# A graph recurrent cell, turned so that nodes lie on partitions and its biases come from a product

## The chip, the cores and the metric

The kernel runs on one core of a Trainium2 chip. The metric is the time of one execution on the device in microseconds (us), the median of several runs. Engines are TensorE (PE, its weight loads PEld), VectorE (DVE), ScalarE (ACT), GpSimd (POOL) and SyncE (SP); each works through its own list of instructions in order, and semaphores tie the lists together.

## What is computed

x is 64 graphs of 128 nodes with 128 features. h is relu of the layer norm of x. Three things are made of h per graph: a two-layer convolution over the nodes (`x_conv`, 1 and 17 taps, batch norms, a residual), messages summed over neighbours with weights from a three-dimensional embedding and the adjacency (`x_nmp`), and a gated recurrent cell on both:

```python
x_in = jnp.concatenate([x_conv, x_nmp], axis=-1)
gi = x_in @ w_ih.T + b_ih
gh = x @ w_hh.T + b_hh                    # x is h here
r = jax.nn.sigmoid(gi_r + gh_r)
z = jax.nn.sigmoid(gi_z + gh_z)
nn_ = jnp.tanh(gi_n + r * gh_n)
return (1.0 - z) * nn_ + z * x            # added to the block's input
```

Each of gi and gh has three parts of 128 columns (r, z, n). The sigmoids are computed as half of a tanh of half the argument plus a half.

## The kernel before

The 64 graphs go through in eight pairs (s = 0 to 7; NP = 8) of two halves (k = 0, 1) of four graphs each (GB = 4). Features lie on partitions: h, the convolution's result and the messages' sum are tiles of 128 features x 512 columns a half, with the four graphs interleaved, so that column 4n + b is node n of graph b (`by_graph` picks one graph, every fourth column). So that products keep float32's precision at the float32r rate, every operand is split into a high and a low part (`h_hi`, `h_lo`, `nmp_hi`, `conv_hi`, `w_hi` and so on), and `split_product` (L1130 to L1135) makes three products of each pair: high times high, high weights times low data, low weights times high data.

The loop is software-pipelined by hand: in `iteration(s)` TensorE makes the convolution of pair s (`conv2_product`), and in between the transposes, first convolution, messages, distances and aggregation of pair t = s + 1 (`h_transposes` L1175, `conv1`, `messages`, `dist_transposes` L1216, `distances` L1228, `aggregate` L1237). After the convolution's last product comes the recurrent cell of pair s, `gru_products` (L1250): per half 27 products of 512 columns, whose stationary operand is a 128 x 128 matrix of `w_hi` or `w_lo` and whose moving operand is the half's data. They go to four PSUM banks, one each for r, z, gh_n and gi_n. ScalarE adds the biases as per-partition vectors (`gru_b`) while it evaluates tanh (`gate_r` L511, `gate_z` L517, `gate_n` L522, `hh_n_half` L505), and VectorE does five elementwise steps of 512 columns a half (L829 to L853). The cell's result is then still features x nodes. Transposes bring it back to nodes x features in the middle of the next iteration (`out_transposes` L1301, called at L1435, between `dist_transposes` and `distances`), and VectorE adds the input (`result`, L858); SP stores it. The very last half does this with plain matmuls against the identity and its negative (`last_transposes`, L1310 and L1313), which add the two terms in PSUM.

ScalarE also copies the transposed distance factors out of PSUM (`dist_sides_out`, L472 and L475), writes the normalized x of pair s + 2 (`x_normed`, L410), and the high parts of the first convolution's result (`a1_high_sums` L454, `a1_high_phases` L460), whose low parts VectorE makes (L715, L720). GpSimd computes 1/sqrt of the variance of each pair (`norm_rstd`, L349). The order of every engine's list is written out by hand (`first_pair`, `second_pair`, `iteration`).

## Time and profile before

| | |
|---|---|
| median of 3 runs | 313.12 us (313.08 to 313.12) |
| profiled execution, first to last instruction (span) | 312.4 us |
| PE busy | 294.6 us (94%), 2030 matmuls |
| PEld busy | 268.2 us (86%) |
| DVE busy | 257.0 us (82%) |
| ACT busy | 179.8 us (58%) |
| POOL busy | 25.9 us (8%) |
| mean granted TensorE clock | 0.992 |

The span is the profiled execution's own time; the runs' median lies 0.7 us above it. Matmuls overlap, so the modelled duration of one is longer than the distance from its start to the next start; in a dense stretch that distance is what one costs. Busy shares are over the whole span. The first 60 us hold the preparation of the weights and the first pair, and the last 9 us the end of the last half.

### The profile page before, as it was taken

What the parts mean: (1) busy time and instruction counts of PE and PEld (TensorE: products, weight loads), DVE (VectorE), ACT (ScalarE), POOL (GpSimd) and SP (SyncE); (2) the same over time, 40 slices, a digit from 0 to 9 for tenths busy, and PEclk for the clock granted to TensorE, in tenths of its full rate; (3) what the DMA queues carried; (4) which work ended last, traced back from release to release, by engine and by line L of the source; (5) the groups of instructions that cost most, each with busy time, mean ns of one, the idle gap of its engine ahead of it and who ended that gap; (6) DMA issues with size and microseconds to landing.
All of it is one profiled execution on the core that took longest, in us unless ns stands there. A gap on an engine that the chain in (4) does not pass through costs nothing.

```text
span 312.4 us, 5842 instructions
## 1 busy us (share of the span) xinstructions
PE 294.6 (94%) x2030; PEld 268.2 (86%) x2030; DVE 257.0 (82%) x621; ACT 179.8 (58%) x330; POOL 25.9 (8%) x36
## 2 busy tenths in 40 slices
PE   6978679899899999999999999999999999999985
PEld 6877668699898999889998999899988999899864
DVE  6699997998999898978897789969897888755362
ACT  1676493799339851895449751994269554530340
POOL 7200300400002000200020000200020000100000
PEclk9999999999999999999999999999999999999996
DMA  6990049276057303930095106730292001001101
GB/s 187 254 206 4 1 123 218 66 150 121 2 132 168 106 3 86 192 111 17 2 216 132 58 3 136 165 105 2 52 213 74 0 21 49 3 0 39 31 13 54
DMA packets 28320, 27.45 MB, mean 88 GB/s; under 512 B 2532, under 2 KB 19956, under 8 KB 28164
## 3 DMA queue, kind: packets, MB, share of 16 engines
q1 hardware_dynamic: 27272, 26.62, 36.7%
q0 software_dynamic: 160, 0.07, 0.5%
q10 hardware_dynamic: 860, 0.40, 0.4%
q8 instruction: 16, 0.26, 0.4%
q14 instruction: 12, 0.10, 0.1%
HBM read 22.88 MB, written 4.19 MB: 87 GB/s over the span
## 4 chain that ended last, share of the span: by engine, by line
PE 79%; issue 8%; DVE 5%; DMA 3%; ACT 2%; SPq 1%; POOL 1%; DVEq 0%; POOLq 0%
PE bank L1131 21%; PE bank L1133 21%; PE bank L1132 21%; PE bank L1243 4%; PE bank L1212 3%; PE bank L1186 2%; PE bank L1301 2%; SPq L278 1%; DMA place<-in_x 1%; DMA edge_m<-in_L_gnn_conv_w 1%; PE bank L1233 1%; PE bank L1353 1%; ACT x_norm L410 1%; POOL rstd L349 1%; PE bank L1310 1%
## 5 line engine op out<-in xcount | busy, mean ns | idle before, releaser
L1131 PE MATMUL bank<-a_hi,w_hi 128*128 128x248 f32 (+2 forms) x328 | 93.8, 286 | 6.2 <-DVE w_lo L872 3.6
L1133 PE MATMUL bank<-a_hi,w_lo 128*128 128x248 f32 (+2 forms) x328 | 91.1, 278 | 0.0
L1132 PE MATMUL bank<-a_lo,w_hi 128*128 128x248 f32 (+2 forms) x328 | 91.0, 278 | 0.0
L1131 PEld LDWEIGHTS bank<-a_hi,w_hi 128*128 128x128 f32 x328 | 61.9, 189 | 8.0 <-issue 5.2
L1132 PEld LDWEIGHTS bank<-a_lo,w_hi 128*128 128x128 f32 x328 | 62.0, 189 | 0.6
L1133 PEld LDWEIGHTS bank<-a_hi,w_lo 128*128 128x128 f32 x328 | 61.8, 188 | 0.0
L349 POOL TENSOR_TENSOR rstd<-var_eps,halves 128x8 f32<-128x8 f32 (+1 forms) x9 | 14.1, 1569 | 199.9 <-DVE var_eps L681 199.9
L1131 PE MATMUL bank<-h_hi,w_hi 128*128 128x512 f32 x64 | 27.2, 425 | 0.7 <-ACT h_hi L437 0.6
L485 ACT ACTIVATE nmp_hi<-bank 128x512 fp32r<-128x512 f32 x16 | 9.5, 592 | 28.7 <-PE bank L1243 28.7
L1132 PE MATMUL bank<-h_lo,w_hi 128*128 128x512 f32 x64 | 25.4, 396 | 0.0
L1133 PE MATMUL bank<-h_hi,w_lo 128*128 128x512 f32 x64 | 25.3, 396 | 0.0
L448 ACT ACTIVATE a_f<-bank,bn_shift,bn_scale 128x512 f32<-128x512 f32 x16 | 12.4, 777 | 21.1 <-PE bank L1133 20.8
L498 ACT ACTIVATE conv_hi<-place 128x512 fp32r<-128x512 f32 x16 | 9.3, 624 | 25.1 <-DVE place L816 25.1
L829 DVE SCALAR_TENSOR_TENSOR place<-place 128x512 f32<-128x512 f32 (+1 forms) x17 | 11.1, 657 | 12.7 <-ACT place L511 12.6
L816 DVE SCALAR_TENSOR_TENSOR place<-bank,bn_scale,place 128x256 f32<-128x256 f32 x32 | 14.0, 478 | 8.9 <-PE bank L1133 8.7
L1133 PE MATMUL bank<-nmp_hi,w_lo 128*128 128x512 f32 x48 | 18.9, 394 | 0.0
L1132 PE MATMUL bank<-nmp_lo,w_hi 128*128 128x512 f32 x48 | 18.9, 393 | 0.0
L1131 PE MATMUL bank<-conv_hi,w_hi 128*128 128x512 f32 x48 | 18.8, 391 | 0.0
L1131 PE MATMUL bank<-nmp_hi,w_hi 128*128 128x512 f32 x48 | 18.8, 391 | 0.0
L1133 PE MATMUL bank<-conv_hi,w_lo 128*128 128x512 f32 x48 | 18.7, 390 | 0.0
L1132 PE MATMUL bank<-conv_lo,w_hi 128*128 128x512 f32 x48 | 18.7, 390 | 0.0
L511 ACT ACTIVATE place<-bank,gru_b 128x512 f32<-128x512 f32 (+1 forms) x17 | 11.2, 664 | 10.5 <-PE bank L1133 9.8
(157 smaller groups left out, 662.0 us busy)
## 6 DMA issues: line engine op xcount, KB each, us to landing
adj_in<-in_adj SPq DMA_DIRECT2D x64, 256.0 KB, 6.2
place<-in_x SPq DMA_DIRECT2D x32, 64.0 KB, 2.4
out<-x_slot SPq DMA_DIRECT2D x32, 64.0 KB
out<-place SPq DMA_DIRECT2D x30, 64.0 KB
x_slot<-in_x SPq DMA_DIRECT2D x28, 64.0 KB, 2.3
place<-in_L_gnn_conv_w SPq DMA_DIRECT2D x1, 1088.0 KB, 7.7
place<-in_L_gnn_w_ih SPq DMA_DIRECT2D x1, 384.0 KB, 5.9
x_slot<-in_x ACTq DMA_DIRECT2D x4, 64.0 KB, 2.3
```

Of the source, the lines that this page charges most:

```text
L349: pool.tensor_tensor(rstd[:, graphs], var_eps[:, graphs], halves[:, graphs], ALU.pow).then_inc(rstd_ready, 1)
L448: act.activation(a1_f[:, 0:4, k, blocks(0, VN)], conv1_bank(t, k)[:, :].rearrange("p (r w) -> p r w", r=4), ACT.Relu, bias=bn_shift[:, 0:1 ...
L485: act.activation(nmp_hi[t % 2][:, half(k)], nmp_bank(t, k)[:, :], ACT.Copy).then_inc(nmphi_ready, 1)
L498: act.activation(conv_hi[:, half(k)], conv_f[:, half(k)], ACT.Relu).then_inc(convhi_ready, 1)
L511: act.activation(part_of(t_r, cols), part_of(bank[B_R][:, :], cols), ACT.Tanh, bias=gru_b[:, 0:1], scale=0.5).then_inc(tr_ready, 1)
L816: dve.scalar_tensor_tensor(to, product, bn_scale[:, 1:2], rest, ALU.mult, ALU.add).then_inc(convf_ready, 1)
L829: dve.scalar_tensor_tensor(part_of(n_buf, cols), part_of(t_r, cols), 1.0, part_of(hh_n, cols), ALU.add, ALU.mult).then_inc(hn_ready, 1)
L1131: pe.matmul(out, w_hi[:, mat, :], hi, start=start, stop=False)
L1132: pe.matmul(out, w_hi[:, mat, :], lo, start=False, stop=False)
L1133: final = pe.matmul(out, w_lo[:, mat, :], hi, start=False, stop=stop)
L1212: m = pe.matmul(bank[banks[c]][:, (b - b0) * MS:(b - b0 + 1) * MS], h_g[b // GB][:, b % GB * N:(b % GB + 1) * N], w_ms[:, :], start=True, ...
L1243: m = pe.matmul(by_graph(nmp_bank(t, k))[:, b], ms_b[:, k * GB + b, 0:D], edge_m[k][:, b * N:(b + 1) * N], start=True, stop=True)
```

## The change

The recurrent cell is turned round: a graph's 128 nodes are the stationary operand (`by_graph(h_hi)` and the like), and three weight matrices side by side are the moving one, 384 columns. One PSUM bank holds one graph: columns n, r, z and gh_n, 128 each. Per graph there are nine products of 384 columns (three each from h, from the messages' sum and from the convolution), and ahead of them one bf16 product of 512 columns with `start=True` that writes the biases: its stationary operand has ones in rows 0, 32 and 64, and its moving operand holds the bias row in three bf16 parts there. GpSimd makes those parts at the start (`gate_biases` reads them), from four loads that SP issues and that spread the bias vectors over the partitions. The per-partition bias vectors, and the four VectorE steps and two GpSimd loads that made them, go.

The result has nodes on partitions, as x has, so the transposes and `last_transposes` go. Gates are evaluated in units of two graphs (256 columns; one tanh for r and z together); the last two graphs of all are units of their own. h is needed with nodes on partitions too: ScalarE computes it again from x (`h_nodes`, eight passes a pair), for which `rstd` and `norm_bias` are kept in three copies. Graphs 4 to 7 of a pair use the banks of graphs 0 to 3 again, except in the last pair. The orders of ScalarE and VectorE around the cell, the banks of the messages and distances, and the place of the two aggregations (now both between graph 3 and graph 4) change with it.

```diff
+        gate_bias = sb("gate_bias", [N, GC])
+        hidden_bias = sb("hidden_bias", [N, 2 * D])
+        bias_parts = sb("bias_parts", [N, GC], BF16)
+        part_rows = sb("part_rows", [N, N], BF16)
...
+        UNITS = [slice(0, 2), slice(2, 4), slice(4, 6), slice(6, 8)]
+        LAST_UNITS = UNITS[:3] + [slice(6, 7), slice(7, 8)]
+        def units(s):
+            return LAST_UNITS if s == NP - 1 else UNITS
+        def unit_count(s, u):
+            return len(UNITS) * s + u + 1
+        def before_unit(s, u):
+            return unit_count(s, u - 2) if u < 4 else unit_count(s, 1)
+        def slots(s, u):
+            first = units(s)[u].start % GB
+            return slice(first, first + units(s)[u].stop - units(s)[u].start)
+        def gate_bank(s, b):
+            if s == NP - 1 and b >= GB:
+                return (B_F0, B_F1, B_R, B_Z)[b - GB]
+            return (B_R, B_Z, B_HN, B_N)[b % GB]
...
+            sp.dma_start(gate_bias[:, N_COL:N_COL + D], b_ih[2 * D:3 * D].partition_broadcast(N)).then_inc(gate_bias_in, 16)
+            sp.dma_start(gate_bias[:, RZ_COL:HN_COL], b_ih[0:2 * D].partition_broadcast(N)).then_inc(gate_bias_in, 16)
+            sp.dma_start(gate_bias[:, HN_COL:GC], b_hh[2 * D:3 * D].partition_broadcast(N)).then_inc(gate_bias_in, 16)
+            sp.dma_start(hidden_bias[:, :], b_hh[0:2 * D].partition_broadcast(N)).then_inc(gate_bias_in, 16)
...
+            pool.wait_ge(gate_bias_in, 16 * 4)
+            pool.tensor_tensor(gate_bias[:, RZ_COL:HN_COL], gate_bias[:, RZ_COL:HN_COL], hidden_bias[:, :], ALU.add
+                               ).then_inc(bias_chain, 1)
+            pool.memset(part_rows[:, :], 0.0).then_inc(bias_chain, 1)
+            pool.wait_ge(bias_chain, 2)
+            for part in range(3):
+                pool.memset(part_rows[part * QUAD:part * QUAD + 1, :], 1.0).then_inc(bias_chain, 1)
+            pool.wait_ge(bias_chain, 5)
+            pool.tensor_copy(bias_parts[:, :], gate_bias[:, :]).then_inc(bias_chain, 1)
+            pool.wait_ge(bias_chain, 6)
+            pool.tensor_tensor(gate_bias[:, :], gate_bias[:, :], bias_parts[:, :], ALU.subtract).then_inc(bias_chain, 1)
+            pool.wait_ge(bias_chain, 7)
+            for part in (1, 2):
+                rows = slice(part * QUAD, (part + 1) * QUAD)
+                pool.tensor_copy(bias_parts[rows, :], gate_bias[rows, :]).then_inc(bias_chain, 1)
+            pool.wait_ge(bias_chain, 9)
+            pool.tensor_tensor(gate_bias[rows, :], gate_bias[rows, :], bias_parts[rows, :], ALU.subtract
+                               ).then_inc(bias_chain, 1)
+            pool.wait_ge(bias_chain, 10)
+            pool.tensor_copy(bias_parts[rows, :], gate_bias[rows, :]).then_inc(gate_bias_ready, 1)
+            pool.wait_ge(gate_bias_ready, 1)
...
+            def h_nodes(s, k):
+                if s == 0:
+                    act.wait_ge(w_lo_ready, splits_until("b"))
+                act.wait_ge(nbias_ready, s + 2 if s else k + 1)
+                if s > 0:
+                    act.wait_ge(y_ready, unit_count(s - 1, 2 * k + 1))
+                for b in range(k * GB, (k + 1) * GB):
+                    act.activation(h_rows[:, b, :], x_slots[s % 4][:, b, :], ACT.Relu, bias=norm_bias[s % 3][:, b:b + 1],
+                                   scale=rstd[s % 3][:, b:b + 1]).then_inc(nodes_ready, 1)
...
+            def gates_rz(s, u):
+                act.wait_ge(gru_done, unit_count(s, u))
+                wait(act, zn_ready, before_unit(s, u))
+                act.activation(t_rz[:, slots(s, u), :], gate_cols(s, u, RZ_COL, HN_COL), ACT.Tanh, scale=0.5
+                               ).then_inc(rz_ready, 1)
...
+                if s + 2 < NP:
+                    x_normed(s + 2, 0)
+                gates_rz(s, 0)
+                gates_rz(s, 1)
+                gate_n(s, 0)
+                if ahead:
+                    nmp_high(t, 0)
+                gate_n(s, 1)
                 if ahead:
                     nmp_high(t, 1)
-                gates(s)
+                if s + 2 < NP:
+                    x_normed(s + 2, 1)
+                gates_rz(s, 2)
+                gate_n(s, 2)
...
+            def n_hidden(s, u):
+                dve.wait_ge(rz_ready, unit_count(s, u))
+                wait(dve, y_ready, before_unit(s, u))
+                dve.scalar_tensor_tensor(n_buf[:, slots(s, u), :], t_rz[:, slots(s, u), 0:D], 1.0,
+                                         gate_cols(s, u, HN_COL, GC), ALU.add, ALU.mult).then_inc(hn_ready, 1)
+            def n_argument(s, u):
+                dve.wait_ge(hn_ready, unit_count(s, u))
+                hidden = n_buf[:, slots(s, u), :]
+                dve.scalar_tensor_tensor(hidden, hidden, 0.5, gate_cols(s, u, N_COL, N_COL + D), ALU.mult, ALU.add
+                                         ).then_inc(npre_ready, 1)
...
+            def z_times_h(s, u):
+                graphs = units(s)[u]
+                dve.wait_ge(rz_ready, unit_count(s, u))
+                dve.wait_ge(nodes_ready, PB * s + graphs.stop)
+                rows = h_rows[:, graphs, :]
+                dve.scalar_tensor_tensor(rows, t_rz[:, slots(s, u), D:2 * D], 1.0, rows, ALU.add, ALU.mult
+                                         ).then_inc(zh_ready, 1)
+            def add_x(s, u):
+                graphs = units(s)[u]
+                dve.wait_ge(zh_ready, unit_count(s, u))
+                rows = h_rows[:, graphs, :]
+                dve.scalar_tensor_tensor(rows, rows, 0.5, x_slots[s % 4][:, graphs, :], ALU.mult, ALU.add
+                                         ).then_inc(zx_ready, 1)
...
+            def result(s, u):
+                graphs = units(s)[u]
+                dve.wait_ge(zn_ready, unit_count(s, u))
+                dve.wait_ge(zx_ready, unit_count(s, u))
+                dve.scalar_tensor_tensor(x_slots[s % 4][:, graphs, :], n_buf[:, slots(s, u), :], -0.5, h_rows[:, graphs, :],
+                                         ALU.mult, ALU.add).then_inc(y_ready, 1)
...
+                gates(s)
+                if ahead:
+                    nmp_low(t, 0)
+                n_side(s, 0)
+                if ahead:
                     nmp_low(t, 1)
-                gates(s)
+                n_side(s, 1)
+                n_gate_in(s, 2)
+                z_side(s, 2)
+                n_side(s, 2)
...
+            def gate_product(out, mat, hi, lo, b, stop, done=None):
+                high, low = by_graph(hi)[:, b], by_graph(lo)[:, b]
+                w_high, w_low = (w[:, mat:mat + 3, :].rearrange("i m o -> i (m o)") for w in (w_hi, w_lo))
+                pe.matmul(out, high, w_high, start=False, stop=False)
+                pe.matmul(out, high, w_low, start=False, stop=False)
+                final = pe.matmul(out, low, w_high, start=False, stop=stop)
+                if done is not None:
+                    final.then_inc(done, 1)
...
+            def gate_biases(s, b):
+                if s == 0 and b == 0:
+                    pe.wait_ge(gate_bias_ready, 1)
+                if s == NP - 1 and GB <= b < GB + 2:
+                    pe.wait_ge(nmplo_ready, 2 * s + 2)
+                elif s == NP - 1 and b >= GB:
+                    pe.wait_ge(npre_ready, unit_count(s, 0))
+                elif b >= GB:
+                    pe.wait_ge(npre_ready, unit_count(s, (b - GB) // 2))
+                elif s == 0:
+                    if b < 2:
+                        pe.wait_ge(edge_ready, 2)
+                    else:
+                        pe.wait_ge(nmplo_ready, b - 1)
+                else:
+                    pe.wait_ge(npre_ready, unit_count(s - 1, 2 + b // 2))
+                    if s + 1 < NP and b < 2:
+                        pe.wait_ge(edge_ready, 2 * (s + 1) + b + 1)
+                    if s + 1 < NP and b == 2:
+                        pe.wait_ge(msb_ready, 3 * (s + 1) + 3)
+                pe.matmul(bank[gate_bank(s, b)][:, :], part_rows[:, :], bias_parts[:, :], start=True, stop=False)
...
+            def gru_hidden(s, graphs):
                 p = s % 2
                 for b in graphs:
+                    k, at = b // GB, bank[gate_bank(s, b)]
+                    gate_biases(s, b)
+                    gate_product(at[:, RZ_COL:GC], HH, h_hi[p][:, half(k)], h_lo[p][:, half(k)], b % GB, False)
+                    pe.wait_ge(nmplo_ready, 2 * s + k + 1)
+                    i = nmp_half(s, k)
+                    gate_product(at[:, N_COL:HN_COL], IH + 3, nmp_hi[i][:, :], nmp_lo[i][:, :], b % GB, False)
+            def gru_conv(s, graphs):
                 for b in graphs:
+                    k = b // GB
+                    pe.wait_ge(convhi_ready, 2 * s + k + 1)
+                    pe.wait_ge(convlo_ready, 2 * s + k + 1)
+                    gate_product(bank[gate_bank(s, b)][:, N_COL:HN_COL], IH, conv_hi[:, half(k)], conv_lo[:, half(k)], b % GB,
+                                 True, gru_done if b + 1 in [g.stop for g in units(s)] else None)
+            def gru_unit(s, u):
+                for b in range(units(s)[u].start, units(s)[u].stop):
+                    gru_hidden(s, (b,))
+                    gru_conv(s, (b,))
...
-                out_transposes(s - 1, 0, OUT_BANKS[0])
-                out_transposes(s - 1, 1, OUT_BANKS[1])
...
+                gru_hidden(s, range(GB))
+                gru_conv(s, range(GB))
+                if ahead:
                     aggregate(t, 0)
-                    gru_products(s, 0, lambda: aggregate(t, 1))
-                else:
-                    gru_products(s, 0)
-                gru_products(s, 1)
+                    aggregate(t, 1)
+                for u in range(2, len(units(s))):
+                    gru_unit(s, u)
```

## Rows read from the trace of the kernel before

**Rows 1.** The page: DMA busy tenths in 40 slices, and the chain by engine.
```profile
DMA  6990049276057303930095106730292001001101
...
PE 79%; issue 8%; DVE 5%; DMA 3%; ACT 2%; SPq 1%; POOL 1%; DVEq 0%; POOLq 0%
```

**Rows 2.** Busy time by stretch: us, each engine (instructions), granted clock, DMA share, GB/s.
```profile
206.83:241.10 34.27, 34.27 (x245) 31.57 (x244) 29.44 (x70) 21.41 (x40) 1.99 (x2) 1.00 0.38 86
304.70:307.60 2.90, 2.86 (x12) 2.89 (x13) 1.51 (x5) 0.21 (x1) 0.00 (x0) 1.00 0.18 53
```

**Rows 3.** Matmuls of one steady pair in order: start us, us, line, output<-inputs, shapes.
```profile
184.38 1.14 PE L1301 MATMUL bank<-ident,place 128*128 128x128 f32 x8
185.28 0.36 PE L1131 MATMUL bank<-a_hi,w_hi 128*128 128x256 f32 x1
...
186.42 0.62 PE L1233 MATMUL bank<-dist_rT,dist_lT 128*128 128x128 bf16 x8
186.85 0.36 PE L1131 MATMUL bank<-a_hi,w_hi 128*128 128x240 f32 x1
...
192.42 1.05 PE L1243 MATMUL bank<-edge_m,ms_b 128*128 128x128 f32 x8
193.23 0.48 PE L1131 MATMUL bank<-h_hi,w_hi 128*128 128x512 f32 x1
...
206.43 0.39 PE L1133 MATMUL bank<-conv_hi,w_lo 128*128 128x512 f32 x1
206.66 1.03 PE L1186 MATMUL bank<-ident,x_norm 128*128 128x128 f32 x8
```

**Rows 4.** Weight loads by form: count | busy us, mean ns | idle before.
```profile
L1243 PEld LDWEIGHTS bank<-edge_m,ms_b 128*128 128x128 f32 x128 | 15.8, 191 | 1.5 <-issue 0.9
...
L1131 PEld LDWEIGHTS bank<-h_hi,w_hi 128*128 128x128 f32 x64 | 12.1, 189 | 2.5 <-ACT h_hi L437 0.7 <-issue 0.3
...
L1186 PEld LDWEIGHTS bank<-ident,x_norm 128*128 128x128 f32 x64 | 8.1, 150 | 0.7
...
L1301 PEld LDWEIGHTS bank<-ident,place 128*128 128x128 f32 x60 | 7.9, 210 | 0.1
...
L1310 PEld LDWEIGHTS bank<-ident,place 128*128 128x128 f32 x8 | 2.0, 327 | 1.7 <-issue 1.7
```

**Rows 5.** Timeline of the end: TensorE's last products and the last result on VectorE.
```profile
303.07 0.40 PE L1133 MATMUL bank<-conv_hi,w_lo 128*128 128x512 f32 x1
...
305.75 1.10 PE L1313 MATMUL bank<-edge_m,place 128*128 128x128 f32 x4
306.68 1.10 PE L1310 MATMUL bank<-ident,place 128*128 128x128 f32 x4
...
308.85 0.29 DVE L865 SCALAR_TENSOR_TENSOR place<-bank,place 128x128 f32<-128x128 f32 x1 [0.18 <-PE bank L1313]
```

**Rows 6.** Timeline of the same steady pair: ScalarE, then VectorE.
```profile
185.11 0.38 ACT L475 ACTIVATE dist_rT<-bank 128x256 bf16<-128x256 bf16 x1
...
197.69 1.04 ACT L460 ACTIVATE a_hi<-a_f 128x1024 fp32r<-128x1024 f32 x1
...
200.82 1.65 ACT L410 ACTIVATE x_norm<-place,norm_bias,rstd 128x128 f32<-128x128 f32 x4
...
199.27 1.22 DVE L720 TENSOR_TENSOR a_lo<-a_f,a_hi 128x1024 fp32r<-128x1024 f32 x1
```

**Rows 7.** Groups by form: a 256-column step of VectorE, a 512-column tanh of ScalarE.
```profile
L829 DVE SCALAR_TENSOR_TENSOR place<-place 128x256 f32<-128x256 f32 x2 | 0.8, 426 | 0.5 <-ACT place L511 0.5
...
L517 ACT ACTIVATE place<-bank,gru_b 128x512 f32<-128x512 f32 x15 | 10.4, 690 | 0.0
```

**Rows 8.** GpSimd in order of time: a cast, pair 1's rstd, a late step.
```profile
1.57 0.29 POOL L342 CAST ident_b<-ident 128x128 bf16<-128x128 f32 x1
...
33.28 2.16 POOL L349 TENSOR_TENSOR rstd<-var_eps,halves 128x8 f32<-128x8 f32 x1 [17.86 <-DVE var_eps L681]
...
265.11 1.76 POOL L370 TENSOR_SCALAR edge_m<-ident 128x128 f32<-128x128 f32 x1 [33.78 <-PE bank L1243]
```

More of the change, by code:

```diff
@@ L109, in gnn_block @@
         conv_f = placed(PC)
-        t_r, t_z, hh_n, n_buf = (placed(GC) for _ in range(4))
-        z_h = [placed(GC) for _ in range(2)]
+        t_rz = placed(2 * GC).rearrange("n (g c) -> n g c", c=2 * D)
+        n_buf = placed(GC).rearrange("n (g d) -> n g d", d=D)
+        h_rows = placed(PC).rearrange("n (b d) -> n b d", d=D)
         later[0] = GRU_AT + 9 * D - 2 * PC
@@ L127, in gnn_block @@
         var_eps = sb("var_eps", [N, PB])
-        rstd = sb("rstd", [N, PB])
-        norm_bias = sb("norm_bias", [N, PB])
+        rstd = [sb(f"rstd{i}", [N, PB]) for i in range(3)]
+        norm_bias = [sb(f"norm_bias{i}", [N, PB]) for i in range(3)]
         x_norm = sb("x_norm", [N, PB, D])
@@ L147, in gnn_block @@
         dist_rT = sb("dist_rT", [128, 2, N], BF16)
-        nmp_hi = [sb(f"nmp_hi{p}", [D, PC], F32R) for p in range(2)]
-        nmp_lo = [sb(f"nmp_lo{p}", [D, PC], F32R) for p in range(2)]
+        nmp_hi, nmp_lo = ([sb(f"nmp_{part}{i}", [D, GC], F32R) for i in range(3)] for part in ("hi", "lo"))
         conv_hi = sb("conv_hi", [D, PC], F32R)
         conv_lo = sb("conv_lo", [D, PC], F32R)
-        bank = [ctx.enter_context(nc.psum_tensor(f"bank{k}", [128, GC], F32)) for k in range(8)]
+        banks = [ctx.enter_context(nc.psum_tensor(f"banks{k}", [128, 2 * GC], F32)) for k in range(4)]
+        bank = [banks[k // 2][:, k % 2 * GC:(k % 2 + 1) * GC] for k in range(8)]
         B_CA, B_CB, B_R, B_Z, B_HN, B_N, B_F0, B_F1 = range(8)
@@ L210, in y_rows, with gate_cols, nmp_half @@
             return out[s * PB + b].rearrange("(v r) d -> r v d", r=4)
-        END_PARTS = [(i, slice(i * GC // 2, (i + 1) * GC // 2)) for i in range(2)]
-        def part_of(ap, cols):
-            if cols == slice(0, GC):
-                return ap
-            first = cols.start * GB // GC
-            return ap.rearrange("p (n b) -> p n b", b=GB)[:, :, first:first + GB // 2]
+        UNITS = [slice(0, 2), slice(2, 4), slice(4, 6), slice(6, 8)]
[13 more added lines that the diff above has]
+            return (B_R, B_Z, B_HN, B_N)[b % GB]
+        def gate_cols(s, u, first, last):
+            graphs = units(s)[u]
+            b = gate_bank(s, graphs.start)
+            if graphs.stop - graphs.start == 1:
+                return bank[b][:, first:last].unsqueeze(1)
+            return banks[b // 2][:, :].rearrange("n (g c) -> n g c", g=2)[:, :, first:last]
+        def nmp_half(t, k):
+            return 0 if k == 0 else 1 + t % 2
         def by_graph(ap):
-            return ap[:, :].rearrange("p (n b) -> p b n", b=GB)
+            return ap.rearrange("p (n b) -> p b n", b=GB)
         def blocks(first, last):
@@ L326, in _ @@
                 iteration(s)
-            for b in (*range(GB), GB, GB + 2):
-                sp.wait_ge(y_ready, 2 * NP - 1 + max(0, b - GB + 1))
+            for b in (0, 1, 2, 3, 4, 6):
+                sp.wait_ge(y_ready, unit_count(NP - 1, b // 2))
                 store_y(NP - 1, b)
@@ L484, in nmp_high @@
                 act.wait_ge(nmp_done, 2 * t + k + 1)
[L485 removed]
+                act.activation(nmp_hi[nmp_half(t, k)][:, :], nmp_bank(t, k)[:, :], ACT.Copy).then_inc(nmphi_ready, 1)
             def g_scaled(s):
@@ L1113, in _ @@
                 iteration(s)
-            first, second = END_PARTS
-            end = (NP - 1, 1)
-            result(NP - 1, 0, END_OUT_BANKS[0])
-            n_hidden(*end, *first)
-            n_hidden(*end, *second)
-            n_argument(*end, *first)
-            n_argument(*end, *second)
-            z_times_h(*end, *first)
-            z_times_n(*end, *first)
-            z_times_h(*end, *second)
-            z_times_n(*end, *second)
-            for b in range(GB):
-                last_result(b)
+            last = NP - 1
+            n_gate_in(last, 3)
+            z_side(last, 3)
+            n_gate_in(last, 4)
+            z_side(last, 4)
+            n_side(last, 3)
+            n_side(last, 4)
         @block.tensor
@@ L1338, in gru_transposes @@
                 if i == 2:
-                    pe.wait_ge(edge_ready, 2)
+                    pe.wait_ge(hhi_ready, 4)
+                    pe.wait_ge(hg_ready, 4)
                 natural = [hh_nat[:, gate, :] for gate in range(3)]
-                natural += [ih_nat[:, gate, part * D:(part + 1) * D] for gate in range(3) for part in range(2)]
+                natural += [ih_nat[:, gate, part * D:(part + 1) * D] for part in range(2) for gate in (2, 0, 1)]
                 for k in range(3):
```

357 lines of the change are left out of this document (110 added, 247 removed).

## The prediction, made before the changed kernel ran

> **What bounds the kernel now.** I read the page's chain first: 79% of the span is matmul [rows 1]. The table of stretches then shows why. From about 104 us each pair of four-graph halves takes 34.27 us, and TensorE is busy for all of it, at the granted clock 1.00 (the 2.4 GHz level), while VectorE is busy 29.44 and ScalarE 21.41 us [rows 2]. Six pairs look like this or nearly so. So in the middle a microsecond of TensorE is a microsecond of the kernel; before about 60 us VectorE, ScalarE and one GpSimd step set the pace, and at the end a chain after the last product does. In the list of matmuls of one pair [rows 3] a start-to-start distance counts, not the modelled duration: a 512-column product every 0.23 us (206.43 to 206.66), a 128-column bf16 one every 0.054 (0.43 us for eight, 186.42 to 186.85). The recurrent cell, 54 products and one aggregation of 0.81 us, runs from 193.23 to 206.66, so the 54 take 13.43 - 0.81 = 12.62 us.
>
> **The products, part by part.** Per graph the change makes nine products of 384 columns, 72 per pair; 72 x 384 and 54 x 512 are the same number of columns. By columns alone one costs between 0.160 (384 at the bf16 rate) and 0.172 us (three quarters of 0.23): 11.5 to 12.4 us a pair.
>
> But the operands change places. The stationary one was a contiguous matrix of w_hi or w_lo; now it is one graph's 128 nodes out of h_hi, nmp_hi or conv_hi, where four graphs are interleaved, so that each element lies 16 bytes behind the last. The trace has such loads in two places. Output transposes read z_h this way: 210 ns a load against 150 ns for contiguous x_norm [rows 4]. The closing matmuls L1310 and L1313 read theirs so too: 327 ns for L1310 against 191 ns for the contiguous aggregation [rows 4], and they start every 0.2325 us (four from 305.75 to 306.68 [rows 5]) where eight contiguous ones take 0.81 [rows 3], at the granted clock 1.00 [rows 2]. So the strided load, not the columns, paces them. Which of the two does the new load resemble? Contiguous, a load for these products takes 189 ns, as that of the plain matmul (191) and not as that of the transpose (150). I therefore take 0.2325 us for a strided load and, as it is longer than 384 columns, for the product. The other end is a load that hides behind the columns: 0.172. The Trainium skill (SBUF — State Buffer, section Door 1: The DMA port swizzle) says that a read which enters a new 16-byte line with every access pays a penalty; the rows on L1310 agree.
>
> The bias product comes on top: 512 bf16 columns, from 4 x 0.054 = 0.215 to 0.23 us; I take 0.22. Its own stationary matrix is contiguous. Before it the last product needs only its columns (0.172), behind it the next strided load outlasts it (0.2325). A graph then costs 8 x 0.2325 + 0.172 + 0.2325 = 2.26 us, a pair 18.1: +5.5 against 12.62. With hidden loads a pair costs 72 x 0.172 + 8 x 0.22 = 14.1: +1.5.
>
> Gone from TensorE are eight output transposes, 0.90 us (184.38 to 185.28), and what the first product behind such a switch takes longer (0.48 at 193.23 against 0.39 at 206.43, both of 512 columns [rows 3]): -0.99 in all. They lay between the distance transposes and the distance products, where they hid ScalarE's copies: these end at 185.49 [rows 6], the products start at 186.42, so 0.93 of cover loses 0.99: +0.1.
>
> Steady pair: 5.5 - 0.99 + 0.1 = +4.6; six of them +27.7.
>
> **The other engines.** VectorE gets 24 steps of 256 columns a pair at 0.43 us for twelve of 512, which by its rows for 256 columns (0.43 [rows 7]) and 1024 (1.22 [rows 6]) take 0.69: 10.3 for 8.3 us. ScalarE gets eight relu passes over x (four take 1.65 [rows 6]), four two-gate tanh and four shorter ones for eight 512-column steps of 0.69 [rows 7]: at most +3.5. With 29.44 and 21.41 before, both stay under the new 39 us of a pair. Their order matters in one place. Graphs 4 and 5 need the banks of graphs 0 and 1, which are free after ScalarE's tanh and two VectorE steps. ScalarE's second a_hi copy ends 6.3 us after the last convolution product (192.42 to 198.73 [rows 6]); the change puts four x_norm passes (1.65) ahead of that tanh (0.69 [rows 7]), and two dependent VectorE steps take 0.95, so the banks are free at 6.3 + 1.65 + 0.69 + 0.95 = 9.6 us. VectorE's own a_lo work, to 200.49, is no later, and conv_lo, which stands before that work's two steps, is done by about 197.8: 5.4 us after 192.42, while the first convolution product of the cell is asked for after four graphs' other products, at 6.3. With strided loads TensorE gets there after four graphs, 9.0, and two aggregations, 1.6: at 10.6, no wait. With hidden loads it gets there at 8.7 and waits 0.9.
>
> **First pair.** Same products, no transposes removed: +5.5. The second half of x_norm for pair 2 now stands on ScalarE behind a copy of the first aggregation's result, so the transposes wait for a copy and 1.65 us with 0.8 of the second aggregation as cover: +1.3. Together +6.8.
>
> **Start.** GpSimd gets a chain of seven wide elementwise steps (256 and 512 columns) and four memsets that splits the bias in three, ahead of the rstd step of pair 1, which is on the chain of waits at 33.28 [rows 8]. Its four loads queue on SP behind the first adjacency blocks, and loading goes on to the third or fourth slice of 7.8 us [rows 1]: I put their landing at 27 us. GpSimd's full-width rows are far apart: 0.29 us for 128 columns early on, 1.76 us for 128 columns late, beside a busy VectorE [rows 8]. Seven steps at the first price end by 30 and cost nothing; at the second price they end at 40 and cost 6.7. VectorE is busy without a gap from 27 to 46 us, so I stand nearer the second: +4.5. Four small VectorE steps and two GpSimd DMA issues that go are under 0.5 us, and the four SP issues stand before a wait for VectorE: nothing.
>
> **Last pair and end.** Products +5.5, transposes -0.99 and, of the previous half, -0.5: +4.0. Behind the last product (its end 303.47) the last result came at 309.14, 5.67 us later [rows 5]. Now a 256-column tanh (0.49), then eight dependent or queued 128-column VectorE steps at 0.29 with their hand-overs, some 2.8: 3.3 us. That is -2.4, and what follows the last result stays.
>
> **Sum.** 27.7 + 6.8 + 4.5 + 4.0 - 2.4 = +40.6. The profiled span is 312.4 us and the median of the runs 313.12, so 0.7 lies around the span and stays: 313.1 + 40.6 = 353.7; I say 354.
>
> **Rivals.** *The loads hide.* If the products load as the transposes did (eight strided ones in 0.90 us, 0.113 each), 0.172 holds. Steady pairs cost 1.5 - 0.99 + 0.1 = +0.6, and five of them wait 0.9 for the bank: 6 x 0.6 + 5 x 0.9 = +8.1. The first pair costs 1.5 and about 4.0 of waits: TensorE is then done with the cell some 3.5 us sooner, and ScalarE's x_norm, behind three tanh steps that wait for VectorE, is not; the start 4.5; the last pair 0; the end -2.4. +15.7: 329. For it stands the transpose row, against it that 189 equals 191 and not 150. The Trainium skill (TensorE: Matmul & The Clock Gate, section LDWEIGHTS (loading the stationary operand)) has load time follow the number of columns alone, 128/1.2 GHz = 107 ns as its estimate; by that rule this rival is what happens, and the rows on L1310, 0.2325 for the same 128 columns, disagree. Without the waits and with a start that costs nothing the same case gives 6 x 0.6 + 1.5 - 2.4 = +2.7, 316.
>
> *Faster.* If 384 columns go at the bf16 rate (0.160), a pair is 72 x 0.160 + 8 x 0.215 = 13.2, +0.6, and with the transposes gone each steady pair gains 0.37 and the last 0.9. With no wait at the bank, +0.6 in the first pair, no cost at the start and -2.4 at the end: -2.2 + 0.6 - 0.9 - 2.4 = -4.9, 308. It decides itself where a product is under 0.165 and the bank is free before 8.7 us. The 0.23 for 512 columns, not 0.215, speaks against it, and so does the order on ScalarE.
>
> **Chances.** Strided loads set the pace 0.60, with a range of their own of 345 to 361 (the start 0 to 7, a load 0.22 to 0.24); loads hide, 316 to 336, 0.30; something between (a load of about 0.2) 0.05; faster or level 0.05. What a measurement can tell from no change is about 0.2%, 0.6 us: faster 0.04, same 0.02, slower 0.94. The range leaves out the lowest part of the second case and the highest of the first: 321 to 360.
>
> **What would show it.** In the new profile the starts of the 384-column products lie 0.23 us apart (right) or 0.17 (the rival), their load rows near 320 ns or near 190. A steady pair takes 38.9 us, or 35.8 with an idle TensorE ahead of graph 4's bias product. The bias products stand 0.22 to 0.23 from the next start. GpSimd's rstd of pair 1 starts near 38 us, not 33. From the last product's end to the last result there are 3.3 us. The prediction is wrong if the load rows stay near 190 ns, or if a pair takes less than 36 us.

## The result and the profile of the changed kernel

The changed kernel takes 358.9 us (median of 4 runs, 358.27 to 360.11) against 313.1 (312.64 to 313.12) for the kernel before: a ratio of 1.147, with a 95% interval of 1.144 to 1.150. The forecast was 354 in a range of 321 to 360. The profiled execution took 358.27 us, with a span of 356.2.

The table of stretches of the changed kernel (us; busy time and count of each engine; granted clock, DMA share, GB/s), two steady pairs and the last pair:

```profile
121.65:160.84 39.19, 39.18 (x263) 38.07 (x262) 31.17 (x81) 23.20 (x47) 2.39 (x2) 1.00 0.35 81
160.84:200.01 39.17, 39.16 (x264) 38.05 (x262) 31.16 (x81) 23.21 (x47) 2.39 (x2) 1.00 0.34 82
...
317.60:356.20 38.60, 32.38 (x204) 31.41 (x202) 19.10 (x47) 9.92 (x23) 0.00 (x0) 0.96 0.07 21
```

A steady pair went from 34.27 [rows 2] to 39.18 us, and TensorE (first count) is still busy for all of it, at the same granted clock. The second count, weight loads, rose from 31.57 to 38.05: it now fills the pair too. One graph of the cell in TensorE's timeline (start, modelled us):

```profile
190.73 0.38 PE L1321 MATMUL banks<-bias_parts,part_rows 128*128 128x512 bf16 x1
190.75 0.54 PE L1294 MATMUL banks<-w_hi,h_hi 128*128 128x384 f32 x1
191.13 0.40 PE L1295 MATMUL banks<-w_lo,h_hi 128*128 128x384 f32 x1
191.36 0.40 PE L1296 MATMUL banks<-w_hi,h_lo 128*128 128x384 f32 x1
191.60 0.40 PE L1294 MATMUL banks<-w_hi,nmp_hi 128*128 128x384 f32 x1
...
192.77 0.40 PE L1296 MATMUL banks<-w_hi,conv_lo 128*128 128x384 f32 x1
193.01 0.39 PE L1321 MATMUL banks<-bias_parts,part_rows 128*128 128x512 bf16 x1
```

and the loads of the same pair (count, busy us, mean ns, idle before):

```profile
L1172 PEld LDWEIGHTS banks<-a_hi,w_hi 128*128 128x128 f32 x41 | 7.7, 189 | 0.1
L1295 PEld LDWEIGHTS banks<-w_lo,nmp_hi 128*128 128x128 f32 x8 | 2.7, 332 | 0.0
L1321 PEld LDWEIGHTS banks<-bias_parts,part_rows 128*128 128x128 bf16 x8 | 0.8, 96 | 0.6
```

From 191.13 to 192.77 seven starts lie 0.234 us apart, longer than a 512-column product took before (0.23 [rows 3]) although only 384 columns pass. The load of a graph's interleaved nodes takes 332 ns, as L1310 did (327 [rows 4]), and that of a contiguous matrix still 189. A graph costs 193.01 - 190.73 = 2.28 us, a pair 18.2 instead of 12.62.

Stage by stage, with the starts of each pair's transposes or first convolution product as boundaries:

| stage | before, us | after, us | difference | forecast |
|---|---|---|---|---|
| start, to the transposes of pair 1 | 38.9 | 44.0 | +5.0 | +4.5 |
| first pair | 29.5 | 35.0 | +5.5 | +6.8 |
| second pair | 35.4 | 42.5 | +7.1 | +4.6 |
| five steady pairs | 171.4 | 196.0 | +24.6 | +23.1 |
| last pair and end | 37.2 | 38.8 | +1.6 | +1.6 |
| span | 312.4 | 356.2 | +43.8 | +40.6 |

In the second pair TensorE stands idle in four places (the bracket: idle us, and what ended it), where before it stood for 0.18 at the distance transposes and 0.68 at the distances:

```profile
80.45 0.65 PE L1227 MATMUL banks<-ident,x_norm 128*128 128x128 f32 x4 [0.89 <-ACT x_norm L456]
94.24 0.23 PE L1267 MATMUL banks<-ident_b,dist_l 128*128 128x128 bf16 x1 [0.60 <-DVE dist_r L803]
96.75 0.61 PE L1277 MATMUL banks<-dist_rT,dist_lT 128*128 128x128 bf16 x8 [0.67 <-ACT dist_lT L529]
112.37 0.39 PE L1321 MATMUL banks<-bias_parts,part_rows 128*128 128x512 bf16 x1 [0.60 <-DVE place L875]
```

At the start, GpSimd (its last two steps of the bias split, then the rstd of pair 1) and, in the second fence, the first weight transposes on TensorE:

```profile
36.90 0.60 POOL L413 CAST bias_parts<-gate_bias 32x512 bf16<-32x512 f32 x1
38.38 2.11 POOL L375 TENSOR_TENSOR rstd<-var_eps,halves 128x8 f32<-128x8 f32 x1 [0.88 <-DVE var_eps L721]
```

```profile
5.49 0.42 PE L1348 MATMUL banks<-ident,edge_m 128*128 128x128 f32 x1
9.12 0.47 PE L1391 MATMUL banks<-ident,edge_m 128*128 128x128 f32 x1 [3.21 <-DMA edge_m<-in_L_gnn_w_msg]
```

The rstd starts at 38.38 as forecast (33.28 before [rows 8]), but not for the reason forecast: GpSimd was done at 37.5 and then waited 0.88 us for VectorE. And TensorE waited 3.21 us, to 9.12, for the message weights; the issue of that load stands at 3.07 us (3.04 before), and it landed 6.0 us later, not 3.4. So two things that the forecast did not have put VectorE back: its early steps come 2.9 us late, and some of those from 28 to 38 us are stretched. The same lines of VectorE in the changed kernel and, below, in the run without the split of the bias (e5_no_split):

```profile
28.10 0.66 DVE L783 TENSOR_TENSOR emb_rest<-emb,emb_part 128x32 f32<-128x32 f32 x1
...
31.84 2.17 DVE L760 TENSOR_TENSOR a_lo<-a_f,a_hi 128x1024 fp32r<-128x1024 f32 x1
...
34.60 1.22 DVE L922 TENSOR_TENSOR w_lo<-place,w_hi 128x640 fp32r<-128x640 f32 x1
```

```profile
27.26 0.19 DVE L767 TENSOR_TENSOR emb_rest<-emb,emb_part 128x32 f32<-128x32 f32 x1
...
30.25 1.22 DVE L744 TENSOR_TENSOR a_lo<-a_f,a_hi 128x1024 fp32r<-128x1024 f32 x1
...
32.04 0.81 DVE L906 TENSOR_TENSOR w_lo<-place,w_hi 128x640 fp32r<-128x640 f32 x1
```

With 0.29 more in a fourth step the stretch is 0.47 + 0.95 + 0.41 + 0.29 = 2.1 us.

### The profile page after: what moved, and what is told of

It reads as the page before. It is cut to its first block, busy times and chain, and to the rows that moved or that the text cites. A ratio compares the mean times of both kernels' runs of the same rounds, so it can differ in the third digit from the quotient of the medians.

```text
span 356.2 us, 6352 instructions
## 1 busy us (share of the span) xinstructions
PE 333.2 (94%) x2162; PEld 320.3 (90%) x2162; DVE 272.5 (77%) x713; ACT 193.4 (54%) x393; POOL 32.9 (9%) x44
## 4 chain that ended last, share of the span: by engine, by line
PE 73%; issue 12%; DVE 6%; ACT 3%; DMA 2%; POOL 2%; SPq 1%; POOLq 0%; DVEq 0%; ACTq 0%
PE banks L1295 11%; PE banks L1296 11%; PE banks L1294 10%; PE banks L1172 9%; PE banks L1173 9%; PE banks L1174 9%; PE banks L1321 4%; PE banks L1287 3%; PE banks L1255 3%; PE banks L1227 2%; DMA edge_m<-in_L_gnn_w_msg 2%; POOL rstd L375 1%; DVE w_lo L922 1%; ACT x_norm L456 1%; PE banks L1384 1%
## 5 line engine op out<-in xcount | busy, mean ns | idle before, releaser
L1172 PE MATMUL banks<-a_hi,w_hi 128*128 128x248 f32 (+2 forms) x328 | 94.4, 288 | 5.2 <-DVE w_lo L922 2.4
L1173 PE MATMUL banks<-a_lo,w_hi 128*128 128x248 f32 (+2 forms) x328 | 92.3, 282 | 0.0
L1174 PE MATMUL banks<-a_hi,w_lo 128*128 128x248 f32 (+2 forms) x328 | 92.2, 281 | 0.0
L1172 PEld LDWEIGHTS banks<-a_hi,w_hi 128*128 128x128 f32 x328 | 63.2, 193 | 6.8 <-issue 5.0
L1173 PEld LDWEIGHTS banks<-a_lo,w_hi 128*128 128x128 f32 x328 | 63.4, 193 | 0.5
L1174 PEld LDWEIGHTS banks<-a_hi,w_lo 128*128 128x128 f32 x328 | 63.1, 193 | 0.0
L1294 PE MATMUL banks<-w_hi,h_hi 128*128 128x384 f32 x64 | 34.1, 533 | 0.0
L1294 PE MATMUL banks<-w_hi,conv_hi 128*128 128x384 f32 x64 | 25.6, 399 | 0.0
L1295 PE MATMUL banks<-w_lo,nmp_hi 128*128 128x384 f32 x64 | 25.5, 399 | 0.0
L1295 PE MATMUL banks<-w_lo,h_hi 128*128 128x384 f32 x64 | 25.5, 398 | 0.0
```

Source lines behind the costliest of these rows:

```text
L1172: pe.matmul(out, w_hi[:, mat, :], hi, start=start, stop=False)
L1173: pe.matmul(out, w_hi[:, mat, :], lo, start=False, stop=False)
L1174: final = pe.matmul(out, w_lo[:, mat, :], hi, start=False, stop=stop)
L1294: pe.matmul(out, high, w_high, start=False, stop=False)
L1295: pe.matmul(out, high, w_low, start=False, stop=False)
```

## The experiments

Theory: the 16-byte step of the stationary read sets TensorE's pace in the cell, and a new meeting of DMAs and of GpSimd with VectorE makes the start late. Rivals: the columns or the bank set the pace; GpSimd's order sets the start.

**One slice changed (e1_contiguous).**

```
-  high, low = by_graph(hi)[:, b], by_graph(lo)[:, b]
+  high, low = hi[:, b * N:(b + 1) * N], lo[:, b * N:(b + 1) * N]
```

> Edit: the stationary operand of the 72 gate products of a pair is 128 neighbouring columns instead of every fourth one, so its elements lie 4 bytes apart and not 16; instructions, columns, waits and queues stay (the products then take a mixture of nodes of four graphs as one graph, so the output differs). Theory (the 16-byte step of the load sets the pace): the load rows fall from about 325 to about 190 ns, the 384-column products start 0.17 us apart instead of 0.234, a graph costs about 1.75 instead of 2.28 us, and a steady pair 39.19 - 8 x 0.53 = 35.0 us if nothing waits, up to 35.9 if graph 4 then waits for its bank; in all 322 to 333 us. Rival (384 columns of this type, or two groups in one bank, cost 0.234 themselves): load rows and time stay, 355 to 362 us.

Measured: 335.6 us, ratio 1.069 (1.063 to 1.076). The loads take 188 to 201 ns, the products start 0.175 apart, a steady pair takes 35.75 us. The rival falls; the step of the read costs 3.4 us a steady pair. The sum missed by 2.6 us. The second pair gave almost nothing back (41.8 against 42.5): TensorE waited 2.07 us there for x_norm, where the changed kernel had waited 0.89, and 2.50 instead of 0.60 for graph 4's bank.

```profile
111.25 0.39 PE L1321 MATMUL banks<-bias_parts,part_rows 128*128 128x512 bf16 x1 [2.50 <-DVE place L875]
```

**The prices by themselves (e4_probe).** Groups of eight products behind the last one, all alike but for the step of the stationary operand and the columns:

```
+  for b in range(8):
+      pe.matmul(free[:, 0:384], step(src, 4, b), wide[:, 0:384], start=True, stop=True)
...
```

> Edit: behind the last product, groups of eight independent products are added on TensorE, each group with one step of the stationary operand and one count of columns (their results go to a bank that nothing reads). Theory (a stationary read costs by the step in bytes): for float32r and 384 columns the starts lie 0.17 us apart at 4 bytes, 0.234 at 16 and 32 bytes, and about 0.17 to 0.2 at 8 bytes; at 16 bytes 256, 384 and 512 columns all cost 0.234, while at 4 bytes 256 columns cost 0.117; a float32 transpose at 16 bytes stays at 0.113 as in the kernel before, a float32 product at 16 bytes costs 0.2325 a record against 0.105 at 4; bf16 at 8 bytes (step 4) and at 16 (step 8) is longer than at 2. Rival (any step costs the same, or the columns set it): 8, 16 and 32 bytes alike, or 256 columns at 16 bytes near 0.16.

TensorE's timeline of the run (start of each group of eight; L1498 to L1504 have 384 columns at 4, 8, 16 and 32 bytes, L1506 to L1512 256 columns at the same four steps, L1514 512 columns at 16; L1520 and L1522 are transposes at 4 and 16, L1524 and L1526 float32 products of two records each at 4 and 16, L1529 to L1533 bf16 at 2, 8 and 16):

```profile
350.24 1.56 PE L1498 MATMUL banks<-w_hi,h_hi 128*128 128x384 f32 x8
351.64 1.59 PE L1500 MATMUL banks<-w_hi,h_hi 128*128 128x384 f32 x8
353.06 2.03 PE L1502 MATMUL banks<-w_hi,h_hi 128*128 128x384 f32 x8
354.93 2.11 PE L1504 MATMUL banks<-w_hi,h_hi 128*128 128x384 f32 x8
356.88 1.10 PE L1506 MATMUL banks<-w_hi,h_hi 128*128 128x256 f32 x8
357.82 1.13 PE L1508 MATMUL banks<-w_hi,h_hi 128*128 128x256 f32 x8
358.78 2.04 PE L1510 MATMUL banks<-w_hi,h_hi 128*128 128x256 f32 x8
...
362.58 2.17 PE L1514 MATMUL banks<-w_hi,h_hi 128*128 128x512 f32 x8
364.59 1.00 PE L1516 MATMUL banks<-h_hi,w_hi 128*128 128x128 f32 x8
...
366.39 1.06 PE L1520 MATMUL banks<-ident,h_f 128*128 128x128 f32 x8
367.29 1.13 PE L1522 MATMUL banks<-ident,h_f 128*128 128x128 f32 x8
368.25 1.95 PE L1524 MATMUL banks<-ident,h_f 128*128 128x128 f32 x16
370.04 3.90 PE L1526 MATMUL banks<-ident,h_f 128*128 128x128 f32 x16
373.77 0.61 PE L1529 MATMUL banks<-bias_parts,dist_lT 128*128 128x128 bf16 x8
374.22 0.61 PE L1531 MATMUL banks<-bias_parts,dist_lT 128*128 128x128 bf16 x8
```

An eighth of the distance to the next group is a product's price. At 384 columns: 0.175 us at 4 bytes, 0.178 at 8, 0.234 at 16, 0.244 at 32. At 256 columns: 0.118 and 0.120 at 4 and 8 bytes, 0.234 at 16, the same as 384. So at 8 bytes the load stays hidden behind even 256 columns, and at 16 it is the pace for 256 and 384 columns alike; 512 columns at 16 bytes cost 0.251. Float32 products go from 0.112 to 0.233 a record. Transposes with the 16-byte step cost 0.12 against 0.113, and bf16 0.056 at 2 and 8 bytes, where more was expected at 8. The step costs a 4-byte operand of a plain product, at 16 and 32 bytes and not at 8. The Trainium skill (SBUF — State Buffer, section Door 1: The DMA port swizzle) says that two accesses in each 16-byte line are needed for the full rate: the 4-byte products at 8 and 16 bytes agree; the transposes, at 16 bytes nearly free, do not, and there the measurement decides.

**The bias product (e2_bias_twice).** Each bias product is issued a second time, with `start=False`.

> Edit: the changed kernel with every bias product issued twice, the second adding to the first (so the gates get the bias twice). Theory (a bias product costs its 512 bf16 columns, 0.215 to 0.22, of which the next strided load hides nothing): 64 x 0.215 = 13.8, 372 to 374 us. Rival (a load of the next product runs beside it, so that it costs little): 0 to 6 us more.

Measured: 372.2 us, 13.3 more, but on another chip. The traces give the price more directly: a steady pair takes 40.98 us instead of 39.18, so 1.8 / 8 = 0.225 us a product, and the second bias product starts 0.23 us behind the first. The theory holds.

**The split of the bias (e5_no_split, e3_rstd_first).** In the first, GpSimd's elementwise steps on the bias give way to memsets; in the second, one call moves:

```
+  norm_rstd(2, 1, slice(0, PB))
   pool.wait_ge(gate_bias_in, 16 * 4)
...
-  for t in range(1, NP):
+  for t in range(2, NP):
```

> Edit: GpSimd's split of the bias is left out (the bias parts are set to zero by memset, so the gates get no bias); the bias products and the four loads stay. Theory (VectorE beside GpSimd is what the split costs): VectorE's steps between 28 and 38 us have their lengths of before (1.22 us for 1024 columns and not 2.17, 0.19 for 32 columns and not 0.66), var_eps comes 2.1 us earlier, and the kernel is 1.5 to 2.5 us shorter. Rival (GpSimd's order alone): 4 to 5 us shorter. Second rival (the split is hidden): no change within 0.5 us.

> Edit: on GpSimd the rstd and norm_bias of pair 1 stand ahead of the steps that split the bias, not behind them. Theory (GpSimd's place in the order was not last: its rstd waited 0.88 us for VectorE, whose steps from 28 to 38 us were stretched beside GpSimd's by 2.1 us): var_eps comes 2.1 us earlier, rstd near 36.3 us, but the split now runs beside VectorE's later steps on the weights and stretches those, so the sum moves by -2.2 to +1 us. Rival (the prediction's step: the bias split holds rstd back by its own length): rstd near 33.3 to 34 and 4 to 5 us less in all.

Without the split the kernel takes 355.2 us, 3.7 less; VectorE's steps have their old lengths (the fence above), and the transposes of pair 1 start at 40.98, 3.0 us earlier. Of these, 0.8 were there before the split would begin (GpSimd's second batch-norm step at 16.59 against 17.43), so 2.2 are the split, beside the 2.1 of the stretched steps. The 3.7 lie above the theory's 2.5 and below the rival's 4; part of the difference is not accounted for. The two kernels ran on different chips, and by their ratios (1.132 and 1.147) the difference is some 4.7 us, inside the rival's 4 to 5; so the time does not decide between the two. What decides is the 0.88 us that GpSimd, done with the split, waited for VectorE.

Moved, the split lets the rstd start at 35.23 and those transposes at 40.87, but the next pair's start at 78.45, against 78.96: nearly all of it is lost again. The split then runs beside VectorE's work on the last weights, and stretches a 512-column step from 0.69 to 0.98 us (at 39.93) and a 640-column one from 0.82 to 1.23 (at 42.41). TensorE waits 1.84 us for the latter, and soon after that its granted clock falls to the 1.2 GHz level (a stretch as in the table above, clock 0.51), where the chain of waits runs through its products:

```profile
44.60:51.40 6.80, 6.14 (x27) 5.51 (x26) 6.35 (x9) 3.56 (x8) 1.84 (x2) 0.51 0.81 195
```

In all 357.9 us, a ratio of 1.140 (1.136 to 1.144). In the changed kernel GpSimd's order is not what comes last; its work beside VectorE's is. Two VectorE steps with one tensor input in SBUF, L831 and L704, kept their lengths between the stretched ones (0.74, and 1.63 for eight; before 0.74 and 1.64). The Trainium skill (SBUF — State Buffer, section SBUF: two separate sides) has the two engines lock a shared port for a whole instruction where a VectorE step has two inputs in SBUF: the steps stretched here, L783, L760 and L922, all have two.

**The late weights (e9_late_bias_row, e10_before_early_row).** The change removed two small loads from GpSimd, so that the broadcast of the message bias behind them is issued at 2.54 us and not at 3.60. One run puts it behind the first rstd steps, the other makes it early in the kernel before:

```
-  pool.dma_start(bias_row[:, 0:D], b_msg.partition_broadcast(N)).then_inc(bias_in, 16)
-  pool.dma_start(bias_row[:, D:D + NSE], b_se.partition_broadcast(N)).then_inc(bias_in, 16)
   norm_rstd(0, 0, slice(0, GB))
   norm_rstd(1, 0, slice(GB, PB))
+  (the two lines)
```

> Edit: the changed kernel with GpSimd's two loads of the message bias issued behind the first two rstd steps (near 8.3 us) instead of at 2.54 us; in the kernel before they were issued at 3.60, behind two loads that the change removed. Theory (the earlier issue of this broadcast collides with the load of the message weights, issued at 3.07, which landed 6.0 us after issue here and 3.4 before): the weights land 3.4 us after issue again, the first pair's steps come 2 to 2.9 us earlier, and the kernel is 2 to 3 us shorter. Rival (the landing is longer for another reason): landing stays at 5 to 6 us and the time within 0.7 us.

> Edit: the kernel before with the same two loads of the message bias issued ahead of the two small bias loads, so at about 2.54 us and not 3.60; nothing else. Theory (collision): the message weights land 5 to 6 us after issue and the kernel is 1.5 to 3 us longer. Rival: no change within 0.7 us.

With the late issue the weights land 2.5 us after theirs, and the transposes that waited until 9.12 run at once:

```profile
5.70 0.44 PE L1391 MATMUL banks<-ident,edge_m 128*128 128x128 f32 x1
```

Pair 1 starts at 41.08 instead of 43.95, pair 2 at 77.30 instead of 78.96; the median is 357.7, a ratio of 1.140 (1.134 to 1.146), which by itself could not be told from 1.147. The mirror can: in the kernel before, the early issue makes the weights land 5.5 us after theirs, and the ratio is 1.0072 (1.0044 to 1.0101), some 2 us. The collision is shown, at about 2 us; what in the two loads collides was not looked into.

With the late issue the split comes back as a limit. VectorE's L783 starts 4.1 us earlier than in the changed kernel (at 23.98) and var_eps is done at 33.37, but the rstd starts only 1.6 us earlier, straight behind the split:

```profile
35.18 1.49 POOL L413 CAST bias_parts<-gate_bias 32x512 bf16<-32x512 f32 x1
36.75 1.98 POOL L375 TENSOR_TENSOR rstd<-var_eps,halves 128x8 f32<-128x8 f32 x1
```

So here GpSimd's order holds the rstd back, by 3.4 us, as the prediction had it. In the changed kernel the late weights hide this.

**All operands contiguous, result kept (e6_graph_major, e11_order).** The aggregation writes its bank graph by graph, and the high and low parts are written so from interleaved sources:

```
-  act.activation(conv_hi[:, half(k)], conv_f[:, half(k)], ACT.Relu)
+  act.activation(graphs_of(conv_hi[:, half(k)]), by_graph(conv_f[:, half(k)]), ACT.Relu)
...
```

> Edit: the changed kernel with the operands of the gate products laid out graph by graph, so that the stationary reads are contiguous and the result stays that of the reference: the aggregation writes its bank graph by graph, ScalarE and VectorE write the high and low parts of h and of the convolution graph by graph from interleaved sources, and the first convolution's output is read back in the interleaved order. Theory (the load's step sets the pace, and the copies cost the same in another order, as ScalarE's by-graph copy from a bank takes 0.59 us like the straight one): as the run with contiguous slices, a steady pair 35.4 to 36.3 us, in all 333 to 340. Rival (strided copies on VectorE or ScalarE cost more, and the first two pairs, which wait for them, grow): above 340.

> Edit: the graph-by-graph layout with two more changes: ScalarE's four x_norm passes for the pair after next stand behind the tanh of graphs 0 to 3 and not ahead of it, and GpSimd's two loads of the message bias are issued behind the first rstd steps. Theory (with short products the bank of graph 4 waits for ScalarE's order: 0.75 us idle ahead of its bias product in a steady pair, 3.8 in the second): a steady pair 36.0 instead of 36.8 us, the second pair 2 to 4 shorter, the start 1 to 2 shorter, in all 331 to 336. Rival (the bank waits for VectorE's slower strided steps instead, so the order changes nothing): steady pair 36.5 or more and 339 to 342 in all.

The first takes 342.2 us, above the theory's 340: the rival was right. Groups of ScalarE and VectorE in it (count, busy us, mean ns, idle before):

```profile
L558 ACT ACTIVATE conv_hi<-place 128x512 fp32r<-128x512 f32 x4 | 4.3, 1119 | 8.9 <-DVE place L860 8.9
L497 ACT ACTIVATE h_hi<-banks 128x512 fp32r<-128x512 f32 x5 | 3.1, 619 | 0.0
```

```profile
L738 DVE TENSOR_TENSOR h_lo<-h_f,h_hi 128x512 fp32r<-128x512 f32 x4 | 4.4, 1096 | 1.1 <-ACT h_hi L497 1.1
```

A 16-byte step in SBUF costs those engines as well: 1119 ns for conv_hi instead of 625, 1096 for h_lo instead of 693; from a bank (h_hi, 619 against 625) it costs nothing. TensorE now waits for graph 4's bank, 0.75 us in a steady pair and 3.83 in the second. With ScalarE's order changed and the late broadcast the second run takes 334.4 us, as the theory had it; the steady pair takes 36.4 instead of 36.8, nearer the rival's 36.5 than the theory's 36.0, and the wait is 0.39 there and 0.94 in the second pair. That is still 2.1 us a pair over the kernel before. A graph there takes 1.81 us (from one bias product to the next, 182.78 to 184.60), eight 14.5 against 12.62: the bias products alone outweigh the transposes that went (0.99). With the two waits (0.39 and 0.17 at the distances) this makes 1.4 of the 2.1; the rest was not looked into.

**Back to the kernel before (e8_before_end, e12_before_late_row, e13_before_row_end).** What was learnt applies to it too: L1310 and L1313 load with the 16-byte step, and the broadcast meets its weight loads. The late broadcast is the edit shown above; the end's is this:

```
-  dve.scalar_tensor_tensor(part_of(z_h[k], cols), part_of(t_z, cols), 1.0, hs, ALU.add, ALU.mult)
+  dve.scalar_tensor_tensor(end_part(z_h[k], cols), part_of(t_z, cols), 1.0, hs, ALU.add, ALU.mult)
...
-  pe.matmul(bank[END_OUT_BANKS[1 + b]][:, 0:D], by_graph(z_h[1])[:, b], ident[:, :], start=True, stop=False)
+  pe.matmul(bank[END_OUT_BANKS[1 + b]][:, 0:D], z_h[1][:, b * N:(b + 1) * N], ident[:, :], start=True, stop=False)
```

> Edit: the kernel before with the last half's two gate results written graph by graph, so that the closing float32 products read a contiguous stationary operand. Theory (step of 16 bytes): their load rows fall from 327 to 193 ns and their starts from 0.2325 to 0.11 us a record; eight records stand on the end's path, so the end is 0.5 to 1.0 us shorter, 312.2 to 312.8. Rival (VectorE's strided writes cost what the loads save, or the path goes elsewhere): within 0.3 us of before.

> Edit: the kernel before with GpSimd's two loads of the message bias issued behind the first two rstd steps and not at 3.60 us. Theory (this broadcast still stretches the two weight loads there, 3.7 and 3.4 us against 2.3 and 2.5 in the changed kernel with the late issue): the first conv products come about 1 us earlier and the kernel is 0.5 to 1.2 us shorter. Rival (VectorE's x_norm is last there anyway): within 0.4 us.

> Edit: both edits of the kernel before together: the late loads of the message bias and the last half's gate results written graph by graph. Theory: the end is 0.7 us shorter (8.2 instead of 8.9 us from the last product's end to the end of the span), the start 0.5 to 1.2, so 1.2 to 1.9 us, 0.4 to 0.6%. Rival (the start's gain is taken up by a later wait): 0.3 to 0.8 us.

The end alone gives 0.999 (0.9955 to 1.0025): unclear by time. In its trace the closing records start 0.11 us apart, VectorE's two writes take 0.61 instead of 0.42, and from the last cell product's end to the end of the span there are 8.2 us instead of 8.9. The late broadcast alone gives 0.9953 (0.9929 to 0.9977), both together 0.9944 (0.9917 to 0.9971): 312.7 us against 314.8 on that chip. That version is faster than both kernels, and by 0.6% than the one before the change. By time it cannot be told from the late broadcast alone, so the end's gain is shown in the trace only. Its loads at the end:

```profile
L1316 PEld LDWEIGHTS bank<-ident,place 128*128 128x128 f32 x8 | 1.0, 191 | 1.9 <-issue 1.9
```

## Why the prediction held, and where it did not

- **Strided loads set the pace: right.** 0.234 us a product for 0.2325, loads of 308 to 332 ns for "near 320". The choice between the two price rows decided the forecast, and the probe shows why both were true: transposes are spared, plain 4-byte products are not.
- **Bias product: right in the sum, wrong in what would show it.** 0.225 us where 0.22 was taken. But the modelled start of the next product lies 0.04 us behind the bias product's, not 0.22 to 0.23; its price is seen from one bias product to the next, and by doubling it.
- **Steady pair: +4.9 for +4.6.** The products cost 5.6 for 5.5, the distances wait 0.17 where 0.1 was taken, and the two aggregations, now together, take 1.79 us (188.94 to 190.73) where they took 0.81 and 0.80, which the sum did not have. TensorE does not wait for graph 4's bank in a steady pair, as forecast; with contiguous operands it does (0.15, and 0.75 with the slower copies).
- **"Six pairs look like this or nearly so": the step that failed.** The second pair grew by 7.1, because its x_norm (0.89), distance inputs (0.60 for 0.18) and graph 4's bank (0.60) stand late on ScalarE and VectorE. With the distances (0.67 for 0.68) its waits grew by 1.9 us, of the 2.2 by which it grew more than a steady pair. The wait for x_norm had been booked, as 1.3, to the first pair, which grew by 5.5 for 5.5 of products.
- **Start: the right number for the wrong reason.** +5.0 for +4.5, and that they agree is luck. The split ended at 37.5, inside the text's 30 to 40, but it did not hold the rstd back by standing ahead of it, as VectorE came later still; only without the collision does it (e9_late_bias_row). Here it stretches VectorE's steps (2.1 us), and the rest is the broadcast that the removed GpSimd loads let go 1.1 us earlier (2 to 2.9). The text priced those removed issues at "under 0.5 us", as a gain, and did not ask what moves up behind them.
- **End: sizes off, sum right.** From the last product's end to the last result 2.7 us (349.98 to 352.63) instead of 3.3; the last pair's products cost 4.3 for 4.0, and behind the last result, where nothing was to change, there are 3.6 us instead of 3.3.
- **Around the span: mis-sized.** The text took 0.7 us, from one execution's span and other runs' times. Runs of the kernel before for which both are known have 1.8 (311.1 and 312.91), and those of the changed kernel 2.0 to 3.1. With 2.1 in the profiled execution, and a median 0.6 above it, this makes 2.0 of the 5.2 us between the sum, 353.7, and 358.9; the stages make 3.2. What lies around the span was not looked into.
- **The rival "loads hide"** gave 329; with contiguous slices the kernel takes 335.6. Its steady pair came out (35.75 for 35.8), but by luck: TensorE waits 0.15 us for graph 4's bank where 0.9 was taken, and a graph costs 1.81 us where 1.77 was. Of the second pair's waits it had the one for x_norm (4.0, in the first pair; 2.07 measured), but not the 2.50 at graph 4's bank.

## What to carry to other kernels

Before an operand is made the stationary one, look at the step between its elements: for 4-byte products 8 bytes were free here, and 16 made the load the price, so that 384 columns cost as much as 512 had. When something is removed from a queue, ask what behind it now starts earlier and what it meets. And check that a steady-state price holds in the first pairs, where other engines are the late ones.

## What the runs showed of the chip beyond that

- A transpose with the 16-byte step costs 0.12 us against 0.113, a float32 product 0.233 against 0.112 a record, with the same source.
- ScalarE and VectorE pay for a 16-byte step in SBUF (625 to 1119 ns, 693 to 1096) but ScalarE not for one in a bank (625 and 619).
- At the start of the changed kernel the granted clock fell to 0.50, the 1.2 GHz level, from 36 to 42 us, after TensorE had stood idle for 2.37 us, waiting for w_lo; products then start 0.21 us apart instead of 0.115. Pair 1's x_norm, which ends at 44.20, hid nearly all of it. With the late broadcast (e9_late_bias_row) a wait of 2.31 us, to 34.24, was followed by products at the full clock.
